# Decoder layer, second attention: projection copied by ScalarE and added on GpSimd, routing statistics one step later

**Profiler page.** How to read it: one execution, slowest core, us unless ns; L and a number is a source line. 1 busy time by engine, 2 the same in 40 slices (tenths; PEclk the granted TensorE clock), 3 DMA queues, 4 the chain that set the end, 5 groups by cost and what they waited for, 6 DMA issues and landing times. The chain is left out here.

```text
span 742.0 us, 17020 instructions
## 1 busy us (share of the span) xinstructions
PE 656.8 (89%) x6417; PEld 476.8 (64%) x6417; DVE 447.2 (60%) x1142; ACT 337.4 (45%) x639; POOL 347.2 (47%) x380
## 2 busy tenths in 40 slices
PE   1699999999889988899989899799999999999790
PEld 0356666666667766677764465468888887689570
DVE  3166776767778889898974799403333333343246
ACT  2367777776668767766654423212222222222000
POOL 6012222212534334534312554486777777776472
PEclk9899999999999999999999999989999999999755
DMA  7232333355452333222311440028999999896597
GB/s 247 28 62 47 67 84 83 85 103 106 96 116 66 66 65 76 67 38 60 96 37 43 123 118 0 0 68 216 253 249 241 242 259 237 229 255 134 123 348 247
DMA packets 112064, 94.27 MB, mean 127 GB/s; under 512 B 59760, under 2 KB 95856, under 8 KB 111984
## 3 DMA queue, kind: packets, MB, share of 16 engines
q1 hardware_dynamic: 96368, 74.57, 37.6%
q0 software_dynamic: 10240, 14.16, 10.5%
q10 hardware_dynamic: 5376, 4.46, 2.0%
HBM read 60.26 MB, written 24.50 MB: 114 GB/s over the span
## 5 line engine op out<-in xcount | busy, mean ns | idle before, releaser
L1398 POOL DMA_INDIRECT sum_d<-outs,targets x64 | 91.8, 1435 | 36.9 <-issue 13.4
L786 DVE TENSOR_REDUCE mx<-Sc 128x16 f32<-128x1024 f32 x64 | 78.2, 1223 | 34.4 <-PE Sc L430 34.1
L1231 PE MATMUL Sc<-xT,wgu_sb 128*88 128x96 f32 x1024 | 95.1, 246 | 1.4 <-issue 0.7
L1468 DVE TENSOR_TENSOR hid<-sil,Sc 88x192 f32<-88x192 f32 x64 | 22.4, 350 | 118.6 <-issue 66.9
L1231 PEld LDWEIGHTS Sc<-xT,wgu_sb 128*88 128x88 f32 x1024 | 89.3, 157 | 1.8 <-issue 1.7
L654 ACT COPY ET<-ring 128x512 f32<-128x512 f32 x128 | 68.9, 589 | 40.5 <-PE ring L442 37.8
L458 PEld LDWEIGHTS O<-vbd,ET 128*64 128x64 f32 x2048 | 66.5, 138 | 29.4 <-issue 16.9
L790 DVE TENSOR_TENSOR E<-Sc,mx 128x1024 f32<-128x1024 f32 x64 | 78.4, 1225 | 6.9 <-DVE mx L786 0.5
L442 PE MATMUL ring<-ident,E 128*128 128x128 f32 x512 | 69.6, 279 | 12.3 <-ACT E L693 12.3
L458 PE MATMUL O<-vbd,ET 128*64 128x34 f32 x2048 | 73.6, 225 | 3.6 <-ACT ET L654 3.0
L430 PE MATMUL Sc<-kbd,qT 64*64 64x256 f32 x1024 | 71.6, 382 | 3.8 <-DMA kbd<-kT 3.8
(11 more groups left out here) (200 smaller groups left out, 1202.9 us busy)
## 6 DMA issues: line engine op xcount, KB each, us to landing
wgu_sb<-in_wgu_dram SPq DMA_DIRECT2D x64, 352.0 KB
wd_sb<-in_wd_dram SPq DMA_DIRECT2D x64, 176.0 KB
sum_d<-zeros SPq DMA_DIRECT2D x16, 524.0 KB, 6.1
kbd<-kT SPq DMA_DIRECT2D x248, 32.0 KB, 2.2
X<-in_x_dram SPq DMA_DIRECT2D x8, 512.0 KB, 6.5
rows_d<-xhT SPq DMA_DIRECT2D x8, 512.0 KB, 2.9
xnT<-sum_d SPq DMA_DIRECT2D x8, 512.0 KB, 8.8
out_dram<-X ACTq DMA_DIRECT2D x8, 512.0 KB, 4.0
```

The lines of the kernel that those rows point to most:

```text
L786: nc.vector.reduce_max(mx[:, m % 2, :], sc, AX.X).then_inc(s_mx, 1)
L1231: last = nc.tensor.matmul(GP[e % 2][0:MH, CAP * u:CAP * (u + 1)], wgu[:, j, 4 * MH * c + MH * u:4 * MH * c + MH * (u + 1)], xT[:, e % 2, c ...
L1398: pool.indirect_dma_start(w["sums"][e % 2], bass.IndirectOffsetOnAxis(ap=targets[:, e:e + 1], axis=0), outs[:, e % EB, :], None, compute_o ...
```

**Starting point.**

| | before |
|---|---|
| median of 3 runs | 750.56 us |
| profiled execution | 743.98 us |
| its span in the trace | 742.0 us |
| its mean granted TensorE clock | 0.956 |
| PE, DVE, ACT, POOL busy in 220 to 300 us | 74.71, 70.80, 59.77, 33.03 of 80.00 us |
| the same in 300 to 380 us | 73.39, 71.99, 56.04, 30.26 of 80.00 us |

**Computes.**

```python
x = x + attn(layernorm(x), Wq, bq, Wk, bk, Wv, bv)        # 64 sequences of 64 tokens, E = 256, 16 heads of 16, causal
x = x + (attn(layernorm(x), ctx, ctx) @ Wc.T + bc)        # second attention, keys and values from the context
h = layernorm(x)                                          # feeds the routing (64 experts) and the expert layer
logits = h @ gate_weight.T                                # softmax, best 3 of 8 groups, best 6 experts
x = x + experts(h) + shared(h)                            # capacity 96 rows an expert
```

**Patch.** The projected tile is no longer added to `X` by VectorE straight from the bank. ScalarE copies the bank to a new two-deep SBUF tile `wcs`, which also frees the bank, and GpSimd adds `wcs` to `X`. VectorE's `route_stats` and `route_meanvar` treat tile `m - 3` at step `m` and not `m - 2`. GpSimd's `route_deviation` moves from step `m % 4 == 1` to `m % 4 == 2`, behind `deviation` and ahead of `values`. ScalarE's `route_norm` stays in step `m % 4 == 2`, but moves from ahead of the step's exp to behind it.

```diff
@@ ring_uses
         if crossed(m - 2):
-            uses.append((("WC", m - 2), "dve"))
+            uses.append((("WC", m - 2), "act"))
@@ scalar
+            def cross(m):
+                name = ("WC", m)
+                act.wait_ge(s_fill, ring.filled(name))
+                if m - NT >= 2:
+                    act.wait_ge(s_cross, m - NT - 1)
+                nc.scalar.copy(wcs[:, m % 2, :], bank(name)[:, 0:E]).then_inc(s_act, 1)
+
...
                 if 0 <= m < 2 * NT:
                     probs(m)
+                if crossed(m - 2):
+                    cross(m - 2)
                 if m % 4 == 2 and routed((m - 10) // 4):
                     logit_exp((m - 10) // 4)
-                if m % 4 == 2 and routed((m - 6) // 4):
-                    route_norm((m - 6) // 4)
...
                     if routed((m - 8) // 4):
                         logits((m - 8) // 4)
+                if m % 4 == 2 and routed((m - 6) // 4):
+                    route_norm((m - 6) // 4)
@@ vector
-            def wc(m):
-                name = ("WC", m)
-                dve.wait_ge(s_fill, ring.filled(name))
-                if m % GT == 0:
-                    dve.wait_ge(s_b, m // GT - NG + 1)
-                nc.vector.tensor_tensor(X[:, m - NT, :], bank(name)[:, 0:E], X[:, m - NT, :], ALU.add).then_inc(s_dve, 1)
-
             def route_stats(m):
                 n = m - NT
-                dve.wait_ge(s_dve, ring.saved(("WC", m))[1])
+                dve.wait_ge(s_cross, n + 1)
                 nc.vector.bn_stats(rst[:, n % GT, :], X[:, n, :]).then_inc(s_rst, 1)
...
                 if 0 <= m + 1 < 2 * NT:
                     shift(m + 1)
+                if crossed(m - 3):
+                    route_stats(m - 3)
...
-                if crossed(m - 2):
-                    wc(m - 2)
...
-                if crossed(m - 2):
-                    route_stats(m - 2)
...
-                if crossed(m - 2):
-                    route_meanvar(m - 2)
+                if crossed(m - 3):
+                    route_meanvar(m - 3)
@@ gpsimd
+            def cross(m):
+                if m % GT == 0:
+                    pool.wait_ge(s_b, m // GT - NG + 1)
+                pool.wait_ge(*saved(("WC", m)))
+                nc.gpsimd.tensor_tensor(X[:, m - NT, :], wcs[:, m % 2, :], X[:, m - NT, :],
+                                        ALU.add).then_inc(s_cross, 1)
+
...
-                if m % 4 == 1 and routed((m - 5) // 4):
-                    route_deviation((m - 5) // 4)
+                if m % 4 == 2 and routed((m - 6) // 4):
+                    route_deviation((m - 6) // 4)
...
                 if 0 <= m - 1 < NT:
                     residual(m - 1)
+                if crossed(m - 2):
+                    cross(m - 2)
```

More of the change, by code:

```diff
@@ L213, in attention_phase @@
                          "rc", "att", "oT"))
+    wcs = mem["wcs"]
     Sc, O, banks = mem["Sc"], mem["O"], mem["ring"]
@@ L228, in attention_phase @@
     s_dve = sem("ring_dve")
+    s_cross = sem("cross_added")
     s_k = sem("keys_saved")
@@ L1665, in decoder_layer @@
         mem["oT"] = sb("oT", [128, 2, 2, 128])
+        mem["wcs"] = sb("wcs", [128, 2, E])
         w["wq_sb"] = sb("wq_sb", [128, 2, E])
```

**Predicted.** In the second attention no engine has room (PE busy 73.39, DVE 71.99 of 80 us), so what blocks an in-order queue counts. Sum: -6 + 17 + 1 + 2 = +14 us, or 764.5 us, range 750 to 775.

**Outcome.** New time over old: 1.0388, so slower.

The changed kernel takes 780.89 us (median of 10 runs, 774.84 to 783.38), the kernel before 750.84 us (median of 10 runs). The ratio is 1.0388, 95% interval 1.0353 to 1.0423: about 30 us slower. Ratios leave out a run that is more than 1.5% above the fastest of its kernel, here one of the four with route_norm behind the copies (770.89 us) and one of the kernel before (755.11 us). The profiled execution took 782.72 us with a span of 781.0 us and a mean granted TensorE clock of 0.929, against 0.956 before.

What follows compares the result with a forecast made beforehand.

Steps and rivals of the forecast that it cites:

- That the stall hits five groups, and how it comes about: Second attention: ScalarE, done with exp at 307.4, stands at route_norm until GpSimd's second deviation at about 311.3, in five groups.
- 3.5 us for each of the five: Second attention, groups with both deviations: ScalarE's stall holds up projection and value product, 3.5 us each, 17 us together.
- 6 us gained from VectorE's 13 us: Second attention: 32 additions, 13 us, leave VectorE; with PE idle only some 8% and ACT in the loop, 6 us gained.
- 1 us for the other three groups: Second attention, the three groups other than the five with both deviations: a loss of 1 us together.
- The addition behind values hides in the same stall: Second attention: GpSimd's addition behind the 3.16 us of values delays VectorE's statistics inside ScalarE's stall, with no term of its own.
- 2 us in the tail: In the tail, the copy, the addition and the later statistics were to cost about 2 us.
- The way to a faster kernel, 742 us: Second attention: exp freed of waiting (8 times 1.5 us), all 13 us of VectorE count, slack hides the stall; faster 0.12.

Runs made afterwards that it cites:

- route_norm behind the copies: Changed kernel with route_norm alone moved to step m%4==3, behind the output copy, the probabilities' copies and the projection's copy; 768.07 us, ratio 1.0170.
- the deviations exchanged: Changed kernel with only GpSimd's two deviations of step m%4==2 exchanged, the routing's first; 767.62 us, ratio 1.0191.

**Why the prediction was wrong.**

The prediction was 764.5 us, range 750 to 775, slower with a chance of 0.78. Measured were 780.89 us. The direction held, and so did the mechanism of the stall. The loss was twice what was forecast, 30 us in place of 14 us, above all because the low TensorE clock behind each stall was left out.

**The main cause.** ScalarE works through its queue in order, and route_norm, moved behind exp, waits there for a deviation that GpSimd delivers only behind another one. In one such group ScalarE waits 3.83 us (296.20 to 300.04 us) and then normalizes for 2.07 us, ahead of the output copy that TensorE's projection needs, so TensorE stands for 4.65 us. Behind that wait TensorE works at half its clock. The kernel before with only the later schedule took 780.78 us, the whole loss; with only the copy and the addition handed over it took 749.02 us against 750.60 us, no difference. Computing the awaited deviation 2.0 us earlier gave 767.62 us, and unused matmuls that kept TensorE busy during the stall gave 767.56 us.

How much a group loses is read as a jump. For each tile of scores there is a delay, the time by which VectorE's maximum over it starts later than in the kernel before; a jump is the growth of this delay from one tile to the next.

**That the stall hits five groups, and how it comes about: right.** The forecast had ScalarE waiting from exp's end for about 3.9 us (measured 3.83 us) and losses in the five groups with both deviations. All five are there, as jumps at tiles 41, 45, 49, 53 and 57.

**3.5 us for each of the five: the step that failed.** Measured were 5.6 us on average, 28.1 us in place of 17 us. The missing part is TensorE's clock, for which the sum had no term. TensorE's wait is 4.65 us in all five groups, and behind all five the projection takes 1.88 to 2.05 us in place of 1.03 us. In the group described above the granted clock is 0.51 over 302.5 to 308.5 us, the lower of the two levels (1.2 GHz of 2.4), and the value product takes 1.93 us in place of 1.13 us. With 3.3 us of unused matmuls put into each wait, the wait for the deviation stayed (3.83 to 3.90 us in each of the five groups), the clock of 230 to 380 us went from 0.90 to 1.00, the jumps fell to 3.4 us on average, and the kernel took 767.56 us. So 13.3 us of the 30 us are the low clock. The five jumps were 16.9 us in all without it, so 3.5 us was the right price of the stall at full clock, but the prediction did not say that it held for full clock only.

The Trainium skill, page "TensorE: Matmul & The Clock Gate", section "HAM oscillation — how this bites in real kernels", describes a loop whose waits throttle the array each time, and prices the cold time at half its length. A mean clock of 0.90 over 150 us is 30 us at the lower level, and by that rule an estimated cost of 15 us. The trace shows less: over the same stretch the five jumps were 11.2 us smaller with the clock kept at 1.00.

**6 us gained from VectorE's 13 us: nearly nothing was gained.** Between the stalls the changed kernel's trace gains 4.3 us, but the kernel before with only the hand-over had a ratio of 0.9992 (0.9951 to 1.0033), and the later schedule without the hand-over was as slow as the changed kernel (780.78 us against 780.89 us). In the hand-over alone the statistics waited 18.9 us for GpSimd's additions, and TensorE was busy 139.13 of the 150 us from 230 to 380 us; which of the two kept the gain away was not separated.

**1 us for the other three groups: too small, for a reason outside them.** The last of them that still has scores to come costs 1.9 us. Another 3.4 us arise at tiles 36 to 40, ahead of the first stall. TensorE waits there for the transfer of the block keys, 2.92 us in the kernel before and 3.55 us in the changed one, and the scores behind it take 1.99 us in place of 1.09 us:

```profile
217.82 1.99 PE L432 MATMUL Sc<-kbd,qT 64*64 64x256 f32 x16 [3.55 <-DMA kbd<-kT]
```

The later schedule without the hand-over has this as well (tile 40 is 3.8 us late, after a wait of 3.50 us), the hand-over alone has 1.6 us at tile 40. That it came from the addition queued behind the values is refuted: with the addition moved to the front, tile 37 was as late. Why the transfer ended later, and why this wait was followed by the low clock and the one before was not, stays open.

**The addition behind values hides in the same stall: right.** Moving it to the front gave 778.08 us (776.29 to 780.51), within the spread of the changed kernel's 780.89 us (774.84 to 783.38).

**2 us in the tail: too small, again by the clock.** From tile 63's maximum to GpSimd's first gather for the experts it is 111.1 us before and 116.1 us in the changed kernel, 5.0 us more. For about 10 us of it (414 to 424 us) the granted clock is 0.50, where the kernel before has 1.00. With the unused matmuls the clock stays at 1.00 there too, and the same distance is 112.1 us, 1.0 us more than before. Of the 13.3 us that these matmuls gave, the traces show 9.0 us by tile 63 and 4.0 us in this tail. The expert phase behind it took 256.2 us in the kernel before and 260.9 us in the changed one. All eight traces lie within 256.2 to 262.8 us there, so this difference is not put down to the change.

**The way to a faster kernel, 742 us, did not come.** It needed exp freed of its wait, all of VectorE's 13 us, and slack that hides the stall. Exp did lose its 1.5 us wait behind route_norm, yet the copies of the next step wait for ScalarE longer than exp had waited.

**What to carry to other kernels.**

When work is moved one step later in an engine's queue, look up when its input is ready in the new place, and what stands behind it in that queue; an in-order engine that waits 4 us for one late input holds up everything behind it. Price a new wait of TensorE of several microseconds not only by its length: look in the trace for the granted clock behind waits as long, and add the work that then runs at half speed, also behind the loop. Work taken off an engine that is 90% busy can be worth nothing when another engine of the same loop is as busy or the work comes back as a wait, so measure such a hand-over by itself before building a schedule around it.

**What the runs showed of the hardware.**

- A wait of 2.7 to 2.9 us does not decide the clock by its length alone. With the deviations exchanged, two waits of 2.70 us were followed by a projection of 2.04 us and one of 1.10 us; a wait of 2.92 us for the block keys in the kernel before was followed by scores at full speed (1.09 us), one of 2.83 us, in the kernel with the extra matmuls, by scores at half speed (1.99 us). Behind the changed kernel's 3.55 us wait and its five of 4.65 us the work ran at the lower clock every time. So a wait that is cut from 4.65 us to 2.70 us can still be followed by the low clock, only less often.
- Extra matmuls of no use made the kernel 13.3 us faster than the changed one (767.56 us against 780.89 us), since they kept TensorE at full clock through ScalarE's waits for the deviation, which they did not shorten.
- The low clock can outlast the wait by far: in the changed kernel it was 0.50 over 414 to 424 us, where TensorE was busy for 9.45 of the 10 us, behind a wait of 2.80 us. With the extra matmuls, and in the kernel before, it was 1.00 at the same place.
- ScalarE's copy of 128x256 from the bank took 372 ns and GpSimd's addition of the same size 729 ns, where VectorE's addition straight from the bank had taken 411 ns.
